# A residual sum moved from the first routing stage into the window attention stage

### What does this kernel compute?

```python
x = x + _L0_attn_a_ref(_layernorm(x, axis=-1), L0_attn_a_w_qkv, L0_attn_a_b_qkv)   # window attention
x = x + _L0_ffn_ref(_layernorm(x, axis=-1), L0_ffn_Wg, L0_ffn_w1, L0_ffn_w2)       # routed experts
x = x + _L0_attn_b_ref(_layernorm(x, axis=-1), L0_attn_b_w_qkv, L0_attn_b_w_o)
x = x + _L0_ffn_ref(_layernorm(x, axis=-1), L0_ffn_Wg, L0_ffn_w1, L0_ffn_w2)
# _L0_attn_a_ref ends with: out.transpose(0, 2, 1, 3, 4).reshape(b, n, h * d)
# so the attention's rows, as they are added to x, are a regrouping of (head, window, token, dim)
```

### What does the change do?

The window stage no longer copies x into `x_by_place`. After each batch (two groups) SyncE loads x and the stored attention of the batch before; GpSimd adds them in eight pieces of 128x256, two in each of four tiles; SyncE stores the sum to `x1`. For the last batch GpSimd adds two pieces and VectorE six, behind the last group. The first routing stage reads `x1` alone, with three buffers of x in place of two, adds nothing and stores nothing. The loops of SyncE and GpSimd in the window stage now unroll four groups ahead in place of two.

```diff
@@ window_attention_stage
+    NB, POOL_LAST = NG // 2, 2
-    xb = x_by_place.rearrange("(q p h t) d -> h q t p d", p=128, h=2, t=4)
+    xb = x.rearrange("(b t p) d -> b p t d", t=8, p=128)
+    x1b = x1.rearrange("(b p t) d -> b p t d", t=8, p=128)
+    attb = att.rearrange("b a (A c) m -> a b A (c m)", c=16)
+        XS = sb("xs", [128, 8, D], F32)
+        AS = sb("as", [128, 16, 8, 16], F32)
@@ SyncE
-                sp.dma_start(row(xb[s], i), row(xv, g)).then_inc(x_copied, 16)
+                if s == 0 and not (isinstance(i, int) and i < 2):
+                    store_sum(i - 2)
                 if not (isinstance(g, int) and g == 0):
                     store(g - 1, 1 - s, i if s == 1 else i - 1)
+                if s == 0 and not (isinstance(i, int) and i < 1):
+                    load_batch(i - 1)
+            def load_batch(b):
+                after(sp, sum_stored, b * 16)
+                T.settle(sp)
+                sp.dma_start(XS[:], row(xb, b)).then_inc(xs_loaded, 16)
+                for s in range(2):
+                    sp.wait_ge(att_stored[s], b * 32 + 32)
+                    T.settle(sp)
+                for a in range(2):
+                    sp.dma_start(AS[64 * a:64 * a + 64].rearrange("p c j d -> p (c j d)"), row(attb[a], b)).then_inc(as_loaded, 16)
+            def store_sum(b):
+                sp.wait_ge(sum_ready, b * 8 + 8)
+                T.settle(sp)
+                sp.dma_start(row(x1b, b), XS[:]).then_inc(sum_stored, 16)
-            groups(sp, NG, group)
+            groups(sp, NG, group, 2)
+            store_sum(NB - 2)
             store(NG - 1, 1, NG // 2 - 1)
-            for s in range(2):
-                sp.wait_ge(att_stored[s], 32 * (NG // 2))
-            sp.wait_ge(x_copied, 16 * NG)
+            load_batch(NB - 1)
+            sp.wait_ge(sum_ready, NB * 8 - 8 + POOL_LAST)
+            sp.wait_ge(last_sum_ready, 1)
+            sp.dma_start(x1b[NB - 1], XS[:]).then_inc(sum_stored, 16)
+            sp.wait_ge(sum_stored, 16 * NB)
@@ GpSimd
+            def add_x(b, j):
+                if j == 0:
+                    pool.wait_ge(xs_loaded, b * 16 + 16)
+                    T.settle(pool)
+                    pool.wait_ge(as_loaded, b * 32 + 32)
+                    T.settle(pool)
+                by_slice = lambda v: v.rearrange("p (c d) -> p c d", d=16)
+                nc.gpsimd.tensor_tensor(by_slice(XS[:, j, :]), by_slice(XS[:, j, :]), AS[:, :, j, :], ALU.add).then_inc(sum_ready, 1)
+                pool.wait_ge(sum_ready, b * 8 + j + 1)
+                T.settle(pool)
@@ GpSimd, group(g, s, i), at the end of each tile t
+                    if not (isinstance(i, int) and i == 0):
+                        if s == 0 and t == 3:
+                            add_x(i - 1, 0), add_x(i - 1, 1)
+                        if s == 1 and t < 3:
+                            add_x(i - 1, 2 * t + 2), add_x(i - 1, 2 * t + 3)
-            groups(pool, NG, group)
+            groups(pool, NG, group, 2)
+            for j in range(POOL_LAST):
+                add_x(NB - 1, j)
@@ VectorE, behind its last group
+            dve.wait_ge(xs_loaded, NB * 16)
+            dve.wait_ge(as_loaded, NB * 32)
+            rest = XS[:, POOL_LAST:, :].rearrange("p t (c d) -> p t c d", d=16)
+            nc.vector.tensor_tensor(rest, rest, AS[:, :, POOL_LAST:, :].rearrange("p c t d -> p t c d"), ALU.add).then_inc(last_sum_ready, 1)
@@ routing_stage
-    XB = 3 if att is None else 2
+    XB = 3
-                if att is not None:
-                    for a in range(2):
-                        sp.dma_start(A[q % 2][64 * a:64 * a + 64].rearrange("p c j d -> p (c j d)"), attg[q][a]).then_inc(att_loaded[q % 2], 16)
-                    sp.dma_start(xog[g], XO[g % 3][:]).then_inc(xo_stored[g % 3], 16)
-            def add_attention(q):
-                nc.vector.tensor_tensor(by_slice(XO[q % 3][:]), by_slice(X[q % XB][:]), A[q % 2][:].rearrange("p c t d -> p t c d"),
-                                        ALU.add).then_inc(xo_ready, 1)
@@ hybrid_kernel
-        window_attention_stage(nc, T, x, wqkv_aT, bqkv_a, att, x_by_place)
-        routing_stage(nc, T, R, "r1", x_by_place, wg, att, x1)
+        window_attention_stage(nc, T, x, wqkv_aT, bqkv_a, att, x1)
+        routing_stage(nc, T, R, "r1", x1, wg, True)
```

More of the change, by code:

```diff
@@ L115, in settle, with window_attention_stage @@
         eng.sem_inc(self.settled, 1)
-def window_attention_stage(nc, T, x, wT, bias, att, x_by_place):
+def window_attention_stage(nc, T, x, wT, bias, att, x1):
     N, D = x.shape
@@ L173, in window_attention_stage @@
         o_ready, o_used, dve_seq, pool_seq = sem("o_ready"), sem("o_used"), sem("dve_seq"), sem("pool_seq")
-        first_keys_ready, x_copied = sem("first_keys_ready"), sem("x_copied")
+        first_keys_ready = sem("first_keys_ready")
+        xs_loaded, as_loaded, sum_ready, sum_stored = sem("xs_loaded"), sem("as_loaded"), sem("sum_ready"), sem("sum_stored")
+        last_sum_ready = sem("last_sum_ready")
         var_ready = sem("var_ready")
@@ L593, in __init__, with routing_stage @@
         self.gate = ctx.enter_context(nc.sbuf_tensor("route_gate", [128, self.columns], F32))
-def routing_stage(nc, T, R, stage, x, Wg, att=None, x_out=None):
+def routing_stage(nc, T, R, stage, x, Wg, by_place):
     N, D = x.shape
@@ L607, in routing_stage @@
     assert C % 128 == 0 and N % G == 0 and CH <= 256
-    xg_ = x.rearrange("(g t p) d -> g p t d" if att is None else "(g p t) d -> g p t d", t=TI, p=128)
-    XB = 3 if att is None else 2
-    if att is not None:
-        attg = att.rearrange("b a (A c) m -> b a A (c m)", c=16)
-        xog = x_out.rearrange("(g p t) d -> g p t d", t=TI, p=128)
+    xg_ = x.rearrange("(g p t) d -> g p t d" if by_place else "(g t p) d -> g p t d", t=TI, p=128)
+    XB = 3
     with ExitStack() as ctx:
@@ L617, in routing_stage @@
         xT = [sb(f"xT{s}", [128, 2, G], F32) for s in range(2)]
[L618 to L624, removed]
         wg = sb("wg", [128, 2, 32], F32)
@@ L698, in _ @@
                 sp.dma_start(wg[:, :, 0:E], Wg.rearrange("(k p) e -> p k e", p=128)).then_inc(wg_loaded, 16)
-            for g in range(NG):
-                if att is not None:
-                    sp.wait_ge(xo_ready, g + 1)
-                    sp.dma_start(xog[g], XO[g % 3][:]).then_inc(xo_stored[g % 3], 16)
[L703 to L709, removed]
+            for g in range(NG - XB):
+                sp.wait_ge(xn_ready, g + 1)
+                load(g + XB)
         @block.gpsimd
@@ L720, in _ @@
             nc.gpsimd.iota(columns[:], pattern=[[128, CE]], base=0, channel_multiplier=0, allow_small_or_imprecise_dtypes=True)
-            if att is None:
+            if not by_place:
                 nc.gpsimd.iota(tokens[:], pattern=[[128, R.n_tiles]], base=-N, channel_multiplier=1, allow_small_or_imprecise_dtypes=True)
@@ L762, in normalise @@
                 for t in range(TI):
-                    last = nc.scalar.activation(XN[q % 2][:, t, :], XO[q % 3][:, t, :], ACT.Identity,
+                    last = nc.scalar.activation(XN[q % 2][:, t, :], X[q % XB][:, t, :], ACT.Identity,
                                                 bias=shift[q % 2][:, t:t + 1], scale=rstd[q % 2][:, t:t + 1])
@@ L807, in measure @@
                     after(dve, stats_ready, q)
[L808 to L812, removed]
+                    dve.wait_ge(x_loaded[q % XB], 16 * (q // XB + 1))
+                nc.vector.bn_stats(stats[:, t, :], X[q % XB][:, t, :]).then_inc(measured, 1)
             def gather_statistics(q):
@@ L884, in encode @@
                                         place_row[:].unsqueeze(2).broadcast_to([128, TI, 128]), ALU.is_equal).then_inc(in_row_ready, 1)
-            for g in range(-4 if att is None else -5, NG):
+            for g in range(-4, NG):
                 def ahead(*ts):
@@ L896, in _ @@
                     ahead(*range(TI))
-                if att is not None and here(g + 5):
-                    add_attention(g + 5)
                 if here(g + 4):
@@ L2019, in scratch @@
         return nc.dram_tensor(f"scratch_{name}", shape, dt, kind="Internal").ap()
-    att, x1, x_by_place = scratch("att", [N // S, 2, S, D // 2]), scratch("x1", [N, D]), scratch("x_by_place", [N, D])
+    att, x1 = scratch("att", [N // S, 2, S, D // 2]), scratch("x1", [N, D])
     ot, rd = scratch("ot", [NH // 2, 2, 128, 256]), scratch("rd", [NH // 8, 4, 4, 512])
@@ L2030, in hybrid_kernel @@
         attention_stage(nc, T, "at", x1, qk, v, ot, rd, woT, out)
-        routing_stage(nc, T, R, "r2", out, wg)
+        routing_stage(nc, T, R, "r2", out, wg, False)
         expert_stage(nc, T, R, "e2", out, w1, w2)
```

### What does the profiler show before the change?

How to read it: one execution, slowest core, us unless ns; L and a number is a source line. 1 busy time by engine, 2 the same in 40 slices (tenths; PEclk the granted TensorE clock), 3 DMA queues, 4 the chain that set the end, 5 groups by cost and what they waited for, 6 DMA issues and landing times. The chain is left out here.

```text
span 5641.2 us, 132881 instructions
## 1 busy us (share of the span) xinstructions
PE 5325.6 (94%) x49324; PEld 3599.8 (64%) x49324; DVE 4401.3 (78%) x7256; ACT 3596.1 (64%) x6690; POOL 1567.1 (28%) x2072
## 2 busy tenths in 40 slices
PE   7999667999989989999999999999999996799999
PEld 6777556999988844444444444444444444699998
DVE  7888686555547779999999999999999977655554
ACT  5777553333325558888888888888888885333332
POOL 4565454333320001111111111111111115433332
PEclk9999879999999979999999999999999998999999
DMA  2222392222218942233333233232333324222221
GB/s 75 78 78 83 118 291 72 90 87 87 88 64 315 332 123 76 82 89 86 87 86 90 85 88 87 87 86 82 90 88 88 86 70 128 81 90 87 88 87 48
DMA packets 460813, 581.96 MB, mean 103 GB/s; under 512 B 89426, under 2 KB 339676, under 8 KB 454248
## 3 DMA queue, kind: packets, MB, share of 16 engines
q1 hardware_dynamic: 434696, 510.71, 29.3%
q0 software_dynamic: 24576, 64.56, 3.5%
q10 hardware_dynamic: 1120, 1.07, 0.1%
HBM read 372.15 MB, written 220.19 MB: 105 GB/s over the span
## 5 line engine op out<-in xcount | busy, mean ns | idle before, releaser
L1839 DVE TENSOR_REDUCE at_best<-at_psM 128x2 f32<-128x1024 f32 x2048 | 2380.5, 1216 | 213.9 <-PE at_psM L1900 213.6
L1801 ACT ACTIVATE at_p<-at_psE 128x512 f32<-128x512 f32 x4096 | 2146.3, 600 | 384.7 <-PE at_psE L1927 382.5
L1927 PE MATMUL at_psE<-at_q,at_k 50*128 50x512 f32 x4096 | 1315.7, 444 | 1.5 <-ACT at_p L1801 0.5
L1900 PE MATMUL at_psM<-at_k,at_q 48*128 48x512 f32 x4096 | 1132.2, 439 | 26.5 <-DMA at_k<-scratch_qk 16.4
L1937 PE MATMUL at_psO<-at_p,at_v 128*17 128x256 f32 x16384 | 1133.6, 383 | 0.0
L1927 PEld LDWEIGHTS at_psE<-at_q,at_k 50*128 50x128 f32 x4096 | 621.5, 185 | 543.3 <-ACT at_p L1801 470.6
L1122 ACT ACTIVATE e_h_hi<-e_psH 128x512 fp32r<-128x512 f32 x512 | 306.4, 598 | 919.4 <-PE e_psH L90 776.9
L1196 DVE SCALAR_TENSOR_TENSOR e_h_lo<-e_psH,e_h_hi 128x512 fp32r<-128x512 f32 x512 | 354.0, 691 | 601.2 <-ACT e_h_hi L1122 536.9
L1937 PEld LDWEIGHTS at_psO<-at_p,at_v 128*17 128x17 f32 x16384 | 351.3, 96 | 589.6 <-issue 235.2
L1900 PEld LDWEIGHTS at_psM<-at_k,at_q 48*128 48x128 f32 x4096 | 520.6, 187 | 157.3 <-DVE at_best L1839 110.7
L90 PE MATMUL e_psE<-e_w_hi,e_h_hi 128*128 128x256 f32 x2048 | 582.4, 284 | 0.0
(11 more groups left out here) (208 smaller groups left out, 8166.1 us busy)
## 6 DMA issues: line engine op xcount, KB each, us to landing
e_w_raw<-in_w SPq DMA_DIRECT2D x64, 1024.0 KB
at_q<-scratch_qk SPq DMA_DIRECT2D x768, 64.0 KB, 2.3
at_k<-scratch_qk SPq DMA_DIRECT2D x756, 64.0 KB, 2.3
scratch_qk<-cp_qkh SPq DMA_DIRECT2D x64, 512.0 KB
scratch_qk<-cp_qkl SPq DMA_DIRECT2D x64, 512.0 KB
scratch_ot<-at_oT SPq DMA_DIRECT2D x128, 256.0 KB, 2.5
scratch_v<-cp_va SPq DMA_DIRECT2D x32, 544.0 KB
at_v<-scratch_v SPq DMA_DIRECT2D x126, 136.0 KB, 2.6
```

Of the source, the lines that this page charges most:

```text
L1801: nc.scalar.activation(P[:, u, :], bank(pp, u), ACT.Exp, scale=HD ** -0.5).then_inc(p_ready, 1)
L1839: nc.vector.reduce_max(best[j % 2][:, h, :, qt], psM[h][:], AX_X).then_inc(m_taken, 1)
L1900: last = nc.tensor.matmul(psM[h][:, a, :], Q[j][r, 128 * qt:128 * qt + 128], K[j][r, 512 * h:512 * h + 512], start=True, stop=True)
L1927: nc.tensor.matmul(bank(pp, u), K[j][r, 128 * kc:128 * kc + 128], Q[j][r, 512 * half:512 * half + 512], start=True, stop=True).then_inc(e_ ...
```

### How fast was the old version?

| | before |
|---|---|
| median of 3 runs | 5650.0 us (5646.15 to 5653.04) |
| profiled execution, its span | 5641.2 us |
| PE busy | 5325.6 us (94%) |
| DVE busy | 4401.3 us (78%) |
| ACT busy | 3596.1 us (64%) |
| POOL busy | 1567.1 us (28%) |
| DMA | 581.96 MB, mean 103 GB/s |

### Did it help?

The kernel now needs 1.2% more time.

With the change the kernel takes 5715.0 us (median; 5712.88 to 5719.46) against 5649.3 us of the kernel before in the same rounds: a ratio of 1.012, 95% interval 1.0107 to 1.0133. It is 66 us slower. The profiled execution has a span of 5711.8 us, against 5641.2 us before.

A forecast was written before the change was run, and what follows sets the result against it. The prediction took TensorE to bound the window stage, with GpSimd near its limit, and the transfer engines to fill in the first routing stage. It summed 5650 + 50 + 15 - 54 = 5661 us, range 5621 to 5695 us.

The forecast's parts named there:

- The first routing stage gets lighter: First routing stage: one megabyte a group left of three, no additions before first statistics, shorter first loading; -54 us.
- A new chain at the end of the window stage: Window stage's end: load last attention, add, store sum; three megabytes at 306 GB/s plus three transfer latencies, about +15 us.
- TensorE waits in the window stage: Window stage: GpSimd's additions make copies late, delaying TensorE 2.5 to 3.9 us per pair, near 3.3 over 15: +50 us.
- The strongest way to the other side: Window stage: GpSimd catches up in four tiles without new work, TensorE's delays are absorbed, about 10 us lost; 5621 us.

### Why was the prediction wrong?

The prediction was 5661 us (range 5621 to 5695 us), with slower as the likeliest side at a chance of 0.45; the side was right, the size was not: 66 us in place of 11 us, and 5715 us lies above the range.

The main cause of the outcome is GpSimd's line in the window stage. With the new loads and stores kept, and with GpSimd neither waiting for them nor adding in the groups, the kernel took 5606.4 us against 5645.3 us of the kernel before (ratio 0.9927); with the change it took 5715.0 us against 5649.3 us (ratio 1.012). So what GpSimd waits for and adds costs about 1.9% of the time, some 109 us, and the rest of the change saves 39 us.

Point by point:

- **The first routing stage gets lighter, -54 us: right.** From the first statistics to the table it went from 207.2 to 158.3 us, and its first loading is 7.6 us shorter: together -56.5 us. Its transfers had filled the 16 engines (DMA share 1.02); they no longer do (0.44).
- **A new chain at the end of the window stage, +15 us: right.** From the last bias addition to the next stage it is 20.9 us in place of 5.4 us, +15.6 us. That it agrees so closely is partly luck: the load took 8.3 us from its issue, the store 4.9 us until the next stage began, and the additions between them 3.3 us. The prediction had no price for the additions, and its transfers, 15 us with some 5 us of latencies for which it showed no row, measured 13.2 us.
- **TensorE waits in the window stage, +50 us: this is the step that failed.** The mechanism held: the additions stand in GpSimd's line ahead of the copies that TensorE needs. The term was sized too small: it was 107.7 us, 7.2 us for each of 15 pairs of groups in place of 3.3 us. Of the 7.2 us some 5.3 us are waits for the copies and 1.9 us are matmuls at the lower clock behind them. Three things were missing in the estimate of 2.5 to 3.9 us.
  First, it put no wait for the load into GpSimd's line. The 512 KB loads of the attention landed 5.7 to 9.0 us after their issue, median 7.3 us, and GpSimd stood about 3 us for them in each pair (31.1 us in 11 waits between 100 and 600 us). Where the waits stayed and the additions of the groups were left out, the stage was 42 us longer than before.
  Second, it held the packed additions too cheap. Moved one tile later they waited for no load, and the kernel still took 5707.6 us; the stage was 103 us longer than before, 6.9 us for each pair. The same number of additions spread over all eight tiles of a pair, with no load to wait for, made it 46 us longer. So the packing, with the lower clock that its longer waits bring, costs a little more than the spread additions do (57 against 46 us). And the loss by the wait and the loss by the packed additions do not add (42 and 103 us alone, 108 us together). That either takes nearly the same room ahead of the copies fits this, and is argued, not shown.
  Third, it had no term for a lower clock of TensorE. After a wait of 4.32 us for the copies the granted clock stood at 0.50 from 568 to 574 us, a 1.08 us product took 1.93 us, and the next product came 8.97 us later in place of 6.65 us: 2.3 us in that pair that are no wait at all, and 1.9 us in the mean of eleven pairs. The Trainium skill, in TensorE: Matmul & The Clock Gate, section Why this matters for your kernels, says that idle gaps between bursts of matmuls bring the clock down in the middle of a kernel. The trace agrees here, with 0.50 behind the idle stretch and 0.99 again from 574 us; with the waits kept and the additions left out, only four of twelve waits of 1.9 to 3.1 us had a late next product behind them.
- **The strongest way to the other side, GpSimd catches up and only about 10 us are lost: it did not come about.** Even eight additions that waited for nothing, one behind each tile, lost 46 us.

With the additions GpSimd's line was reckoned to need 39 of about 40 us in a pair of groups. That was near: with spread additions a pair took 42.0 us, and GpSimd waited for VectorE about 4 us of it, which leaves 38 us. Yet the delay came from the place and not from the sum. The value products do not come at even distances, and the copies of one tile in four end just as they are needed; the addition ahead of that product reached TensorE, and those behind the other three tiles hardly did.

What stays open: waits and lower clock can be told apart in the 108 us, an estimated 80 and 28 us from the eleven pairs, but the shares of the load's wait and of the packing cannot, since they do not add. Whether the additions can be placed so that TensorE waits for none of them, behind the other three tiles of a group, ahead of the bias additions or on another engine, was not tried.

### What carries over to other kernels?

An engine that is 60% busy can have no room at all: what counts is the distance from its last result to the use of it by the bound engine, tile by tile, and where this distance is zero each addition there goes straight into the time: one addition of 0.73 us with its gaps put the product that followed it off by 1.0 to 1.4 us. New work that waits for a transfer brings the transfer's landing time into that engine's line, so the landing time belongs in the sum, or the work goes behind a point where the data must already be there. And a long wait of TensorE can cost more than its length, when the matmuls behind it run at the lower clock: here 1.9 us in the mean on top of waits of 3.4 to 4.9 us.

### What was not expected of the hardware?

The length of a wait of TensorE alone did not say whether the clock fell. With the change, every one of eleven waits of 3.4 to 4.9 us had a late product behind it (7.9 to 9.4 us later, in place of 6.65 us). With the waits for the load kept and the additions left out, these are two places of the timeline:

```profile
313.91 1.08 PE L597 MATMUL a_psO<-a_pt,a_va 128*32 128x128 f32 x32 [3.06 <-POOL a_pt L288]
320.51 1.08 PE L597 MATMUL a_psO<-a_pt,a_va 128*32 128x128 f32 x32
...
354.99 1.08 PE L597 MATMUL a_psO<-a_pt,a_va 128*32 128x128 f32 x32 [1.87 <-POOL a_pt L288]
363.07 1.08 PE L597 MATMUL a_psO<-a_pt,a_va 128*32 128x128 f32 x32
```

The wait of 3.06 us left the granted clock at 1.00 (314 to 320 us), and the next product came 6.60 us later; behind the wait of 1.87 us it went to 0.51 (358 to 360 us), and the next product came 8.08 us later. With the additions one tile later, two waits of 2.56 and 2.40 us, with 2.0 busy us from 536 to 538 us between them, brought it to 0.50 (542 to 544 us). The spread additions, with waits of at most 1.6 us, left it at 1.00.

At the end of the window stage GpSimd and VectorE add at the same time, each from two tiles in SBUF: GpSimd's addition took 2.27 us beside VectorE's 1.76 us, and the next one, alone, 0.72 us. The Trainium skill, in SBUF — State Buffer, section Who interferes with whom, says that a VectorE instruction with two SBUF inputs contends with a GpSimd instruction that reads SBUF; the trace agrees with it, 2.27 against 0.72 us. It is worth about 1.5 us here, once.
